# Clamping by a maximum along pairs, and a column copied instead of multiplied

## The chip, the cores and the metric

The kernel runs on all 8 cores of one Trainium2 chip; two cores share each of the 4 sequences, and each works on 640 tokens by itself. The metric is the device time of the slowest core, in microseconds.

## The reference, cut to what matters

An RWKV block comes first and is left out here. Then come 6 layers of windowed attention with a gated feed-forward block, in fp32. What matters is that half of the features of each token come from the token ahead, and that each head of q and k is divided by its clamped norm.

```python
def shift_tokens(t):
    a, s = jnp.split(t, 2, -1)
    s = jnp.pad(s, ((0, 0), (1, 0), (0, 0)))[:, :-1]
    return jnp.concatenate([a, s], -1)

def l2norm(t):
    return t / jnp.maximum(jnp.linalg.norm(t, axis=-1, keepdims=True), 1e-12)

for i in range(DEPTH):      # 6 layers, 16 heads of 64, window of 32 tokens
    x = attn_layer(shift_tokens(x), Wqkv[i], q_scale[i], k_scale[i], Wo[i]) + x
    x = ffn_layer(shift_tokens(x), ln_g[i], ln_b[i], W1[i], b1[i], W2[i], b2[i]) + x
```

## The kernel before

Each core carries 5 tiles of 128 tokens through 6 layers, 30 tile steps, in a pipeline in which one round holds the projection of tile s, the scores of tile s-1, the values of s-2, the output of s-3 and the feed-forward block of s-4. A round takes about 18 us. Each engine has one queue of instructions, in a fixed order, and semaphores tie the queues together. The input of a tile is turned by TensorE into PSUM (`turn_input`), together with one column from the token ahead; VectorE then copies it into a high part (`split_input`) and a rest (`split_low`), shifting one half by a column as it reads. The sums of squares are added by VectorE, clamped by VectorE (`squared_norms`) and raised to the power -0.5 by GpSimd (`inverse_norms`), whose queue has the rotation of k (`rotate_k`) ahead of it. TensorE's projections take the high part first and the rest last.

Of the kernel before, what the change touches and what calls it, by code (L numbers as in the profile page):

```python
# [20 lines left out]
F32R = mybir.dt.float32r  # L21
ALU = mybir.AluOpType
ACT = mybir.ActivationFunctionType
AX = mybir.AxisListType.X

P = 128
B, T, C = 4, 1024, 128
CORES = 8
NT = 5
# [27 lines left out]
def build(nc, x, carry, rw_par, wkT, wvT, wrT, woT, wkeyT, wrecT, wvalT, wqkv, qk_rows, wo, l_par, w1, w2b,  # L57
          rot, turns, mask, out):
    with ExitStack() as ctx:
        def sb(name, shape, dt=F32):  # L60
            return ctx.enter_context(nc.sbuf_tensor(name, shape, dt))

        def sem(name):
            return ctx.enter_context(nc.semaphore(name))

        def heads(ap):
            return ap.rearrange("p (h d) -> p h d", d=DH)
# [1 line left out]

        x_tok = sb("x_tok", [P, NT, 2, C // 2])  # L70
        x_rows = x_tok[:].rearrange("p t a c -> p t (a c)")
        none_before = sb("none_before", [P, C // 2])
        x_in = sb("x_in", [P, NT, C])
        turn_sb = sb("turn_sb", [P, P])
        ident = turn_sb[:]
# [88 lines left out]
        with ExitStack() as rctx:  # L164
# [66 lines left out]
            with nc.Block() as block:  # L231
# [14 lines left out]

                @block.gpsimd
                def _(pool):
                    nc.gpsimd.memset(none_before[:], 0.0)
                    nc.gpsimd.memset(neghalf[:], -0.5)  # L250
                    nc.gpsimd.memset(epscol[:], EPS)
                    nc.gpsimd.memset(hT[:, 0:1], 0.0)
                    nc.gpsimd.memset(h2T[:, 0:1], 0.0)
                    nc.gpsimd.memset(pre_pp[:, 0:1], NEVER)
                    nc.gpsimd.memset(aa[:, 0:1], 0.0)
                    nc.gpsimd.memset(bb[:, 0:1], 0.0).then_inc(consts_set, 1)
                    pool.wait_ge(consts_set, 1)
                    for h in range(2):
                        tiles = slice(h * HT, (h + 1) * HT)
                        rstd_of(pool, mv[:, tiles], ve[:, tiles], rstd[:, tiles], HT, R["aggr"], R["var"], R["rstd"], h + 1)  # L260

                    nc.gpsimd.memset(fh[:], 1.0).then_inc(consts_set, 1)

                    pool.wait_ge(R["outw"], 1)
                    pool.wait_ge(R["sr"], 1)
                    pool.wait_ge(R["aa"], 1)
                    for q, group in enumerate(GROUPS):
                        cols = cols_of(group)
                        after = slice(PRE + cols.start, PRE + cols.stop)
                        nc.gpsimd.tensor_tensor(num[:, cols], outw[:, 0, cols], aa[:, after], ALU.mult).then_inc(R["num"], 1)  # L270
                        pool.wait_ge(R["num"], q + 1)
                        pool.wait_ge(R["e2v"], 1)
                        nc.gpsimd.tensor_tensor(num[:, cols], num[:, cols], e2v[:, cols], ALU.add).then_inc(R["num2"], 1)
                        pool.wait_ge(R["num2"], q + 1)
                        nc.gpsimd.tensor_tensor(num[:, cols], num[:, cols], sr[:, cols], ALU.mult).then_inc(R["y"], 1)

                    for n in (3, 5):
                        for q, group in enumerate(GROUPS):
                            tiles = tiles_of(group)
                            rstd_of(pool, mv[:, tiles], ve[:, tiles], rstd[:, tiles], len(group), R["aggr"], R["var"], R["rstd"], q + n)  # L280
                    pool.wait_ge(const_loaded, 2 * 16)
                    pool.wait_ge(qk_loaded, 16)
# [254 lines left out]

        xs_hi = sb("xs_hi", [P, 2, P])  # L540
        xs_lo = sb("xs_lo", [P, 2, P])
        k_tok = sb("k_tok", [P, 2, INNER])
        sq = sb("sq", [P, INNER])
        ss = sb("ss", [P, 2, HEADS])
        rn_q = sb("rn_q", [P, 2, HEADS])
        rn_k = sb("rn_k", [P, HEADS])
        rot_q = sb("rot_q", [P, 2, INNER])
# [1 line left out]
        kT = sb("kT", [P, PAIRS, WIN + MAIN])  # L549
        v_win = sb("v_win", [P, 2, NW, PAIRS, DH])  # L550
        v_tok = sb("v_tok", [P, 3, 2, PAIRS, DH])
        qT = sb("qT", [P, PAIRS, P])
        mx = sb("mx", [P, HEADS])
        off = sb("off", [P, HEADS])
# [17 lines left out]
        zrs = sb("zrs", [P, NT, 1])  # L572

        x_turned = sem("x_turned")
        xs_high = sem("xs_high")
        xs_split = sem("xs_split")
        k_done, q_done, v_done = ([sem(f"{n}_done{h}") for h in range(2)] for n in "kqv")
        k_read, v_read = ([sem(f"{n}_read{h}") for h in range(2)] for n in "kv")
        q_squared = [sem(f"q_squared{h}") for h in range(2)]
        q_rotated = [sem(f"q_rotated{h}") for h in range(2)]  # L580
        ss_ready = [sem(f"ss_ready_{n}") for n in "qk"]
        ss_clamped = [sem(f"ss_clamped_{n}") for n in "qk"]
        rn_ready = [sem(f"rn_ready_{n}") for n in "qk"]
# [39 lines left out]
        fn_ps = bank[6][:, 3 * P:4 * P]  # L623
        lin_ps = bank[6][:, 0:3 * P].rearrange("p (c t) -> p c t", t=P)
        ffn_ps = bank[6][:, 0:P]
        xs_ps = bank[6][:, HALF - P - 1:HALF]
        gate_ps = bank[7][:, 0:3 * P].rearrange("p (c t) -> p c t", t=P)
        wo_ps = bank[7][:, 3 * P:4 * P]
        turn_ps = (bank[2], bank[3])
# [7 lines left out]
        def wait_tile(eng, s, g):  # L637

            if g >= 0:
                eng.wait_ge(s, g + 1)  # L640
# [32 lines left out]
        with nc.Block() as block:  # L673
# [48 lines left out]
            def _(pool):  # L722
                def inverse_norms(g, w):
                    wait_tile(pool, ss_clamped[w], g)
                    wait_last(pool, (kn_ready, g - 1) if w else (exp_ready, g - 2))
                    to = rn_k[:] if w else rn_q[:, g % 2, :]
                    nc.gpsimd.tensor_tensor(to, ss[:, w, :], neghalf[:], ALU.pow).then_inc(rn_ready[w], 1)  # L727

                def rotate_k(g):
                    wait_tile(pool, kn_ready, g)  # L730
# [9 lines left out]
                    i = scale_table(nc.gpsimd, 0, n)  # L740
                i.then_inc(tab_first, 1)
                nc.gpsimd.memset(x1[0:1, 0, 2, :], 0.0)
                nc.gpsimd.memset(kT[:, :, 0:WIN], 0.0)
                nc.gpsimd.memset(v_win[:, :, 0], 0.0).then_inc(halo_zero, 1)
                for n in range(2, 4):
# [118 lines left out]
            @block.vector  # L864
            def _(dve):

                def squared_norms(g, w):
                    for h in range(2):
                        wait_tile(dve, (q_squared, k_read)[w][h], g)
                    wait_tile(dve, rn_ready[w], g - 1)  # L870
                    nc.vector.tensor_reduce(ss[:, w, :], heads(sq[:]), AX, ALU.add).then_inc(ss_ready[w], 1)  # L871
                    wait_tile(dve, ss_ready[w], g)
                    nc.vector.tensor_scalar(ss[:, w, :], ss[:, w, :], 1e-24, None, ALU.max).then_inc(ss_clamped[w], 1)  # L873

                def rotate_q(g, h):
                    wait_tile(dve, (q_done[0], q_squared[1])[h], g)
# [71 lines left out]
                    wait_tile(dve, f_out, e)  # L948
                    nc.vector.tensor_tensor(x_rows[:, e % NT, :], x1_rows[:, e % NT, :], ffn_ps, ALU.add).then_inc(f_added, 1)

                SHIFTED = (slice(DH, P), slice(1, P + 1)), (slice(0, DH), slice(0, P))

                def split_input(n):
                    wait_tile(dve, x_turned, n)
                    for h in range(2):
                        wait_tile(dve, v_done[h], n - 2)
                    for rows, cols in SHIFTED:
                        i = nc.vector.tensor_copy(xs_hi[rows, n % 2, :].bitcast(F32R), xs_ps[rows, cols])
                    i.then_inc(xs_high, 1)

                def split_low(n):
                    wait_tile(dve, xs_high, n)
                    for rows, cols in SHIFTED:
                        i = nc.vector.tensor_tensor(xs_lo[rows, n % 2, :].bitcast(F32R), xs_ps[rows, cols], xs_hi[rows, n % 2, :],
                                                    ALU.subtract)
                    i.then_inc(xs_split, 1)

# [64 lines left out]
            def _(pe):  # L1032
# [58 lines left out]
                def project(g, what, h):  # L1091
                    wait_tile(pe, xs_high, g)
                    b = layer(g) % 2
                    if g % NT == 0:
                        pe.wait_ge(w_split, 3 * layer(g) + (1, 0, 2).index(what) + 1)
                    done = (q_done, k_done, v_done)[what][h]
                    col = what * INNER + h * HALF
                    for x_, w_ in ((xs_hi, w_hi), (xs_hi, w_lo), (xs_lo, w_hi)):
                        if x_ is xs_lo:
                            wait_tile(pe, xs_split, g)  # L1100
                        i = nc.tensor.matmul(bank[h][:], x_[:, g % 2, :].bitcast(F32R),  # L1101
                                             w_[:, b, col:col + HALF].bitcast(F32R),
                                             start=w_ is w_hi and x_ is xs_hi, stop=x_ is xs_lo)
                    i.then_inc(done, 1)
# [77 lines left out]
                def turn_input(n):  # L1182
                    wait_tile(pe, f_added, n - NT)
                    wait_tile(pe, xs_split, n - 1)
                    t = n % NT
                    before = x_tok[:, t - 1, 0, :] if t else none_before[:]
                    nc.tensor.matmul(xs_ps[0:DH, 0:1], before, ident[:, P - 1:P], start=True, stop=True, skip_group_check=True)
                    nc.tensor.matmul(xs_ps[:, 1:P + 1], x_tok[:, t].rearrange("p a c -> p (a c)"), ident, start=True, stop=True,
                                     is_transpose=True, skip_group_check=True).then_inc(x_turned, 1)

                for s in STEPS:
                    if tile(s):
# [136 lines left out]
```

## Time and profile before

| | before |
|---|---|
| median of 3 runs | 647.63 us (646.65 to 650.57) |
| the profiled execution's own time | 648.67 us |
| its span, slowest core | 646.9 us (cores from 641.7 to 646.9) |
| TensorE busy | 565.7 us, 87% |
| VectorE busy | 542.3 us, 84% |
| ScalarE busy | 505.5 us, 78% |
| GpSimd busy | 468.2 us, 72% |
| granted TensorE clock, mean by core | 0.936 to 0.946 |

The profile page's chain of work that ended last, followed back from the last instruction, gives these shares of the span, by engine and then by line:

```profile
PE 62%; ACT 11%; DVE 9%; issue 4%; DMA 2%; POOL 1%; SPq 0%; DVEq 0%; POOLq 0%; ACTq 0%
PE bank L1038 20%; PE bank L1101 17%; ACT prob L831 9%; PE bank L1164 7%; PE sim L1140 5%; PE bank L1152 5%; PE bank L1077 4%; DVE mx L890 3%; DVE fh L943 2%; DVE off L897 2%; PE bank L1179 2%; DMA w_whole<-wqkv 1%; ACT qT L770 1%; PE sim L1123 1%; PE bank L1159 1%
```

PE is TensorE, PEld its weight loads, DVE VectorE, ACT ScalarE, POOL GpSimd; L873 is line 873 of the kernel before. Busy time is not the same as time on the chain.

### The profile page before, as it was taken

How to read it: one execution, taken by the hardware profiler on the slowest of the kernel's cores; microseconds unless marked ns; L12 is line 12 of the kernel's file. 1: busy time of each engine (PE TensorE's matmuls, PEld its weight loads, DVE VectorE, ACT ScalarE, POOL GpSimd, SP SyncE). 2: the span in 40 equal slices, each digit the busy share in tenths (PEclk: the TensorE clock that was granted, in tenths of full speed). 3: DMA queues.
4: the chain of work that ended last, by engine and by line, in shares of the span. 5: the costliest groups of instructions: out<-in, count | busy, mean ns of one | idle time of the engine just before them, and what ended most of it. 6: DMA issues, size and time to landing. Idle time of an engine off the chain costs nothing.

```text
span 646.9 us, 25920 instructions; the slowest of 8 cores (641.7 to 646.9 us)
## 1 busy us (share of the span) xinstructions
PE 565.7 (87%) x10721; PEld 471.6 (73%) x10721; DVE 542.3 (84%) x1014; ACT 505.5 (78%) x1121; POOL 468.2 (72%) x273
## 2 busy tenths in 40 slices
PE   3246787999999999999999999999999999998773
PEld 2035566788878878888888888788888888887762
DVE  6986576899989979999989999799899999898642
ACT  2513485798989978999989999889999899996710
POOL 2043787688788897778898878987788888887101
PEclk9759687999999989999999999999999999997886
DMA  8111142332243332342522333423335222221100
GB/s 234 55 32 40 45 112 73 77 94 68 62 110 102 92 94 59 79 125 71 170 71 61 110 99 89 115 56 93 101 75 167 69 62 71 69 67 33 44 8 18
DMA packets 42019, 52.95 MB, mean 82 GB/s; under 512 B 11312, under 2 KB 23472, under 8 KB 41904
## 3 DMA queue, kind: packets, MB, share of 16 engines
q1 hardware_dynamic: 40656, 50.64, 29.1%
q8 instruction: 86, 1.41, 0.9%
q10 hardware_dynamic: 1248, 0.66, 0.5%
q14 instruction: 29, 0.24, 0.1%
HBM read 19.30 MB, written 0.33 MB: 30 GB/s over the span
## 4 chain that ended last, share of the span: by engine, by line
PE 62%; ACT 11%; DVE 9%; issue 4%; DMA 2%; POOL 1%; SPq 0%; DVEq 0%; POOLq 0%; ACTq 0%
PE bank L1038 20%; PE bank L1101 17%; ACT prob L831 9%; PE bank L1164 7%; PE sim L1140 5%; PE bank L1152 5%; PE bank L1077 4%; DVE mx L890 3%; DVE fh L943 2%; DVE off L897 2%; PE bank L1179 2%; DMA w_whole<-wqkv 1%; ACT qT L770 1%; PE sim L1123 1%; PE bank L1159 1%
## 5 line engine op out<-in xcount | busy, mean ns | idle before, releaser
L831 ACT ACTIVATE prob<-sim,off,rn_q 128x64 f32<-128x64 f32 x480 | 145.4, 440 | 18.1 <-DVE off L897 17.2
L666 POOL TENSOR_TENSOR rot_k<-k_tok,tab 128x1024 f32<-128x1024 f32 x30 | 71.3, 2376 | 59.3 <-DVE k_tok L885 59.3
L727 POOL TENSOR_TENSOR rn_k<-ss,neghalf 128x16 f32<-128x16 f32 x30 | 90.5, 3015 | 19.5 <-DVE ss L873 19.5
L1101 PE MATMUL bank<-w_hi,xs_hi 128*128 128x512 f32 x180 | 87.2, 485 | 10.3 <-DVE rot_q L668 6.2
L727 POOL TENSOR_TENSOR rn_q<-ss,neghalf 128x16 f32<-128x16 f32 x30 | 87.4, 2913 | 0.1
L871 DVE TENSOR_REDUCE ss<-sq 128x16 f32<-128x1024 f32 x60 | 71.0, 1184 | 10.7 <-ACT sq L795 10.7
L737 POOL TENSOR_TENSOR rot_k<-rot_k 128x1024 f32<-128x1024 f32 x30 | 71.6, 2387 | 2.4
L1101 PE MATMUL bank<-w_hi,xs_lo 128*128 128x512 f32 x180 | 73.1, 406 | 0.0
L1101 PE MATMUL bank<-w_lo,xs_hi 128*128 128x512 f32 x180 | 72.9, 405 | 0.0
L668 POOL TENSOR_TENSOR rot_k<-k_tok,tab 128x1024 f32<-128x1024 f32 x30 | 72.2, 2408 | 0.0
L1038 PEld LDWEIGHTS bank<-turn_sb,rot_q 128*128 128x128 f32 x480 | 61.4, 154 | 7.0 <-issue 3.3
L1038 PE MATMUL bank<-turn_sb,rot_q 128*128 128x128 f32 x480 | 64.7, 294 | 1.9 <-DVE o_tok L912 1.9
L1152 PE MATMUL bank<-wo_sb,oT 128*128 128x128 f32 x480 | 61.6, 282 | 0.0
L1152 PEld LDWEIGHTS bank<-wo_sb,oT 128*128 128x128 f32 x480 | 56.0, 192 | 2.7
L1077 PE MATMUL bank<-v_win,pT 64*32 64x64 f32 x3840 | 50.1, 224 | 6.4 <-issue 5.6
L1164 PE MATMUL bank<-fnT,w_sb 128*128 128x128 f32 x360 | 53.3, 289 | 1.8 <-ACT fnT L822 1.8
L1077 PEld LDWEIGHTS bank<-v_win,pT 64*32 64x32 f32 x3840 | 40.6, 105 | 19.4 <-issue 17.6
L918 DVE COPY oT<-bank 128x512 f32<-128x512 f32 x60 | 41.1, 686 | 15.3 <-PE bank L1038 13.6
L770 ACT ACTIVATE qT<-bank 128x512 f32<-128x512 f32 x60 | 38.8, 646 | 17.9 <-PE bank L1038 17.7
L1140 PE MATMUL sim<-kT,qT 64*32 64x64 f32 x3840 | 51.7, 224 | 1.0 <-issue 1.0
L1101 PEld LDWEIGHTS bank<-w_hi,xs_hi 128*128 128x128 f32 x180 | 35.7, 199 | 19.4 <-DVE rot_q L668 6.9
L1164 PEld LDWEIGHTS bank<-fnT,w_sb 128*128 128x128 f32 x360 | 47.8, 203 | 2.8 <-ACT fnT L822 2.7
(154 smaller groups left out, 1371.3 us busy)
## 6 DMA issues: line engine op xcount, KB each, us to landing
v_win<-v_tok SPq DMA_DIRECT2D x180, 128.0 KB, 2.5
w_whole<-wqkv SPq DMA_DIRECT2D x18, 512.0 KB, 4.7
v_win<-v_tok SPq DMA_DIRECT2D x108, 64.0 KB, 2.0
wo_sb<-wo SPq DMA_DIRECT2D x6, 512.0 KB, 5.0
w_sb<-w SPq DMA_DIRECT2D x6, 384.0 KB, 5.2
w_sb<-w2b SPq DMA_DIRECT2D x6, 192.0 KB, 4.8
x<-x SPq DMA_DIRECT2D x30, 31.8 KB
qk_sb<-qk_rows SPq DMA_DIRECT2D x6, 128.0 KB, 4.1
```

Source lines behind the costliest of these rows:

```text
L666: eng.tensor_tensor(heads(dst[:, 0, :]), heads(src), tab[:, b, n, t, :].unsqueeze(1).to_broadcast([P, m, DH]), ALU.mult)
L668: i = eng.tensor_tensor(dst[:, 1, :].rearrange("p (h a d) -> p h a d", a=2, d=DH // 2), swapped, tab[:, b, n + 1, t, :].rearrange("p (a d) ...
L727: nc.gpsimd.tensor_tensor(to, ss[:, w, :], neghalf[:], ALU.pow).then_inc(rn_ready[w], 1)
L737: nc.gpsimd.tensor_tensor(rot_k[:, 0, :], rot_k[:, 0, :], rot_k[:, 1, :], ALU.add).then_inc(rotk_ready, 1)
L831: i = nc.scalar.activation(prob[:, h, :], sim[:, h % 2, (h // 2) * KEYS:(h // 2 + 1) * KEYS], ACT.Exp, bias=off[:, h:h + 1], scale=rn_q[:, ...
L871: nc.vector.tensor_reduce(ss[:, w, :], heads(sq[:]), AX, ALU.add).then_inc(ss_ready[w], 1)
L1038: last = nc.tensor.matmul(turn_ps[dst][:, m * P:(m + 1) * P], src, ident, start=a == 0, stop=a == len(parts) - 1, is_transpose=True)
L1077: last = nc.tensor.matmul(turn_ps[e][q, i * DH:(i + 1) * DH], pT[rows, i, q], v_win[rows, a % 2, w, i, :], start=True, stop=True, skip_gro ...
L1101: i = nc.tensor.matmul(bank[h][:], x_[:, g % 2, :].bitcast(F32R), w_[:, b, col:col + HALF].bitcast(F32R), start=w_ is w_hi and x_ is xs_hi ...
L1140: last = nc.tensor.matmul(sim[q, h, i * KEYS:(i + 1) * KEYS], qT[feat, i, q], kT[feat, i, keys], start=False, stop=True, skip_group_check= ...
L1152: last = nc.tensor.matmul(wo_ps, oT[:, i, :], wo_sb[:, layer(f) % 2, i, :], start=i == 0, stop=i == PAIRS - 1)
L1164: i = nc.tensor.matmul(to[:, c, :], w1_sb[:, layer(f) % 2, part, c * P:(c + 1) * P], fnT[:], start=True, stop=True)
```

## The change

Two things are changed. The clamp is no longer a maximum with a constant: the sums are written to the first of two places, the second holds the bound, set once, and VectorE takes the maximum along the pair into a tile of its own (`sc`). And TensorE no longer produces the column of the token ahead: the high and the low tiles have one more column in front, which VectorE copies from the last column of the tile before (or from zeros for the first tile of a layer), and the half of the features that is not shifted is written one column further on.

```diff
-        none_before = sb("none_before", [P, C // 2])
...
-                    nc.gpsimd.memset(none_before[:], 0.0)
...
-        xs_hi = sb("xs_hi", [P, 2, P])
-        xs_lo = sb("xs_lo", [P, 2, P])
+        xs_hi = sb("xs_hi", [P, 2, 1 + P])
+        xs_lo = sb("xs_lo", [P, 2, 1 + P])
...
-        ss = sb("ss", [P, 2, HEADS])
+        ss = sb("ss", [P, 2, HEADS, 2])
+        sc = sb("sc", [P, 2, HEADS])
...
+        no_token = sb("no_token", [P, 1])
...
-        xs_ps = bank[6][:, HALF - P - 1:HALF]
+        xs_ps = bank[6][:, HALF - P:HALF]
...
-                    nc.gpsimd.tensor_tensor(to, ss[:, w, :], neghalf[:], ALU.pow).then_inc(rn_ready[w], 1)
+                    nc.gpsimd.tensor_tensor(to, sc[:, w, :], neghalf[:], ALU.pow).then_inc(rn_ready[w], 1)
...
+                nc.gpsimd.memset(ss[:, :, :, 1], 1e-24).then_inc(least_set, 1)
...
+                dve.wait_ge(least_set, 1)
+
+                nc.vector.memset(no_token[:], 0.0).then_inc(xs_halo, 1)
+                dve.wait_ge(xs_halo, 1)
...
-                    nc.vector.tensor_reduce(ss[:, w, :], heads(sq[:]), AX, ALU.add).then_inc(ss_ready[w], 1)
+                    nc.vector.tensor_reduce(ss[:, w, :, 0], heads(sq[:]), AX, ALU.add).then_inc(ss_ready[w], 1)
                     wait_tile(dve, ss_ready[w], g)
-                    nc.vector.tensor_scalar(ss[:, w, :], ss[:, w, :], 1e-24, None, ALU.max).then_inc(ss_clamped[w], 1)
+                    nc.vector.tensor_reduce(sc[:, w, :], ss[:, w], AX, ALU.max).then_inc(ss_clamped[w], 1)
...
                 def split_input(n):
+                    for h in range(2):
+                        wait_tile(dve, v_done[h], n - 2)
+                    wait_tile(dve, xs_split, n - 1)
+                    for x_ in (xs_hi, xs_lo):
+                        first = x_[0:DH, n % 2, 0:1].bitcast(F32R)
+                        if n % NT:
+                            i = nc.vector.tensor_copy(first, x_[0:DH, (n - 1) % 2, P:].bitcast(F32R))
+                        else:
+                            i = nc.vector.tensor_copy(first, no_token[0:DH, :])
+                    i.then_inc(xs_halo, 1)
                     wait_tile(dve, x_turned, n)
-                    for h in range(2):
-                        wait_tile(dve, v_done[h], n - 2)
-                    for rows, cols in SHIFTED:
-                        i = nc.vector.tensor_copy(xs_hi[rows, n % 2, :].bitcast(F32R), xs_ps[rows, cols])
+                    own, moved = (slice(DH, P), slice(0, P)), (slice(0, DH), slice(1, 1 + P))
+                    for rows, cols in (own, moved):
+                        i = nc.vector.tensor_copy(xs_hi[rows, n % 2, cols].bitcast(F32R), xs_ps[rows, :])
...
-                        i = nc.tensor.matmul(bank[h][:], x_[:, g % 2, :].bitcast(F32R),
+                        i = nc.tensor.matmul(bank[h][:], x_[:, g % 2, 0:P].bitcast(F32R),
...
-                    t = n % NT
-                    before = x_tok[:, t - 1, 0, :] if t else none_before[:]
-                    nc.tensor.matmul(xs_ps[0:DH, 0:1], before, ident[:, P - 1:P], start=True, stop=True, skip_group_check=True)
-                    nc.tensor.matmul(xs_ps[:, 1:P + 1], x_tok[:, t].rearrange("p a c -> p (a c)"), ident, start=True, stop=True,
-                                     is_transpose=True, skip_group_check=True).then_inc(x_turned, 1)
+                    nc.tensor.transpose(xs_ps, x_tok[:, n % NT].rearrange("p a c -> p (a c)"), ident).then_inc(x_turned, 1)
```

## Rows read from the trace of the kernel before

**Rows 1.** Chain that ended last, near 325 us: start us, us, what.

```profile
324.78 0.21 PE bank L1187 x2
```

**Rows 2.** Timeline, 306.9 to 315.8 us: start us, us, engine, line, operation.

```profile
306.99 2.41 POOL L668 TENSOR_TENSOR rot_k<-k_tok,tab 128x1024 f32<-128x1024 f32 x1
...
307.53 0.59 DVE L958 CAST xs_hi<-bank 64x128 fp32r<-64x128 f32 x2
...
309.48 2.39 POOL L737 TENSOR_TENSOR rot_k<-rot_k 128x1024 f32<-128x1024 f32 x1
...
309.82 0.48 PE L1101 MATMUL bank<-w_hi,xs_hi 128*128 128x512 f32 x1
...
310.58 1.32 DVE L873 TENSOR_SCALAR ss<-ss 128x16 f32<-128x16 f32 x1
...
315.55 0.17 DVE L873 TENSOR_SCALAR ss<-ss 128x16 f32<-128x16 f32 x1
```

**Rows 3.** VectorE's groups by line: count | busy us, mean ns | idle us before.

```profile
L873 DVE TENSOR_SCALAR ss<-ss 128x16 f32<-128x16 f32 x60 | 39.4, 657 | 2.1
```

More of the change, by code:

```diff
@@ L574, in build @@
         x_turned = sem("x_turned")
+        xs_halo = sem("xs_halo")
         xs_high = sem("xs_high")
@@ L580, in build @@
         q_rotated = [sem(f"q_rotated{h}") for h in range(2)]
+        least_set = sem("least_set")
         ss_ready = [sem(f"ss_ready_{n}") for n in "qk"]
@@ L949, in add_ffn @@
                     nc.vector.tensor_tensor(x_rows[:, e % NT, :], x1_rows[:, e % NT, :], ffn_ps, ALU.add).then_inc(f_added, 1)
-                SHIFTED = (slice(DH, P), slice(1, P + 1)), (slice(0, DH), slice(0, P))
                 def split_input(n):
-                    wait_tile(dve, x_turned, n)
                     for h in range(2):
                         wait_tile(dve, v_done[h], n - 2)
-                    for rows, cols in SHIFTED:
-                        i = nc.vector.tensor_copy(xs_hi[rows, n % 2, :].bitcast(F32R), xs_ps[rows, cols])
+                    wait_tile(dve, xs_split, n - 1)
[6 more added lines that the diff above has]
+                    i.then_inc(xs_halo, 1)
+                    wait_tile(dve, x_turned, n)
+                    own, moved = (slice(DH, P), slice(0, P)), (slice(0, DH), slice(1, 1 + P))
+                    for rows, cols in (own, moved):
+                        i = nc.vector.tensor_copy(xs_hi[rows, n % 2, cols].bitcast(F32R), xs_ps[rows, :])
                     i.then_inc(xs_high, 1)
@@ L962, in split_low @@
                     wait_tile(dve, xs_high, n)
-                    for rows, cols in SHIFTED:
-                        i = nc.vector.tensor_tensor(xs_lo[rows, n % 2, :].bitcast(F32R), xs_ps[rows, cols], xs_hi[rows, n % 2, :],
+                    own, moved = (slice(DH, P), slice(0, P)), (slice(0, DH), slice(1, 1 + P))
+                    for rows, cols in (own, moved):
+                        i = nc.vector.tensor_tensor(xs_lo[rows, n % 2, cols].bitcast(F32R), xs_ps[rows, :], xs_hi[rows, n % 2, cols],
                                                     ALU.subtract)
```

## The prediction

> Where the change acts the kernel is bound by TensorE, which holds 62% of the chain of waits and is 87% busy; VectorE, 84% busy, is close behind. The change takes out two TensorE passes per tile that the chain contains, 0.21 us [rows 1]. If they are on the chain in all 30 tiles, that is 6.3 us. The turned tile stays as it was.
>
> The clamp itself looks expensive, but mostly it waits: unhindered it takes 0.17 us, while the one that begins at 310.58 ends at 311.90, just after GpSimd's addition ends at 311.87 [rows 2]. With a mean of 657 ns, the 60 clamps hold some 29 us above 0.17 us each [rows 3]. The additions and maxima along an axis show no such stretching beside GpSimd, so the new maximum should take about 0.2 us and VectorE gains nearly a microsecond per tile. Little of this reaches the end: GpSimd takes up the clamped sums only after its own addition, and VectorE's next work waits for TensorE. I count 1 us.
>
> Added are two one-column copies per tile ahead of the copy that begins at 307.53, some 0.3 us together at the cost of short VectorE work. TensorE takes the high part only at 309.82, 1.7 us after it is done at 308.12 [rows 2], so 0.3 us disappear in that slack; I count 1 us for its neighbours. The sum is 647.6 - 6.3 - 1 + 1, about 641.5; some of the TensorE time will meet other waits, so 642.5.
>
> The strongest way to the other side: the copies, with one input and both ends in SBUF like the clamp, wait as the clamp did, for GpSimd's product that runs from 306.99 to 309.40. Then the high part comes near 310.2 and the low part after 311, TensorE waits 0.4 to 0.9 us per tile, 12 to 27 us in all, and the time is about 656 us. No row shows a copy of one column, so this stays nearly as likely as the main case.
>
> I predict 642.5 us, with a range of 636 to 660. Chances: faster by over 1% 0.35, within 1% 0.33, slower by over 1% 0.32.

## The result and the profile after

The changed kernel took 650.22 us (median of 20 runs) against 647.62 us for the kernel before (20 runs); the ratio is 1.0038, with a 95% interval of 1.0021 to 1.0056. It is a little slower, by 1.4 to 3.6 us. In some executions (3 of the 20 of either kernel) the cores of a die were granted a lower TensorE clock (in one of them 0.80 beside 0.94) and took up to 7% longer; all ratios, and the medians called undisturbed, leave these out.

| | before | after |
|---|---|---|
| median | 647.62 us | 650.22 us |
| profiled execution's own time | 648.67 us | 649.49 us |
| span of its slowest core | 646.9 us | 647.7 us |
| TensorE busy | 565.7 us | 562.2 us |
| VectorE busy | 542.3 us | 518.2 us |
| the 60 clamps | 39.4 us | 11.2 us |
| VectorE's waits for TensorE ahead of its copy of the turned values | 13.6 us | 37.4 us |

The first row below is the page's busy time after, the next two are its chain, by engine and by line:

```profile
PE 562.2 (87%) x10661; PEld 463.6 (72%) x10661; DVE 518.2 (80%) x1075; ACT 504.1 (78%) x1121; POOL 468.4 (72%) x273
...
PE 30%; DVE 6%; ACT 5%; POOL 4%; issue 2%; DMA 1%; DVEq 0%; POOLq 0%; ACTq 0%
PE bank L1055 9%; PE bank L1118 7%; ACT prob L834 4%; PE bank L1181 4%; PE bank L1169 3%; PE sim L1157 3%; PE bank L1094 2%; DVE mx L898 2%; DVE fh L951 1%; POOL rot_k L739 1%; POOL rot_k L668 1%; POOL rot_k L670 1%; PE bank L1196 1%; DVE off L905 1%; ACT qT L773 1%
```

The chain's shares add up to 48% of the span only: it breaks off on its way back, so its shares are not to be set beside those of before. Both busy times fell as intended, and the time did not follow.

VectorE's groups after (count | busy us, mean ns | idle us ahead, and what ended it), answering to [rows 3]:

```profile
L926 DVE COPY oT<-bank 128x512 f32<-128x512 f32 x60 | 41.2, 686 | 37.4 <-PE bank L1055 37.4
...
L881 DVE TENSOR_REDUCE sc<-ss 128x16 f32<-128x32 f32 x60 | 11.2, 187 | 2.1
```

The clamps gave 28 us back, and VectorE spends 24 of them waiting for TensorE ahead of its copy of the turned values, which is the next instruction behind the clamp of q in 27 of 30 tiles. The one-column copies, by line (shortest/median/longest in ns, then first and last start in us):

```profile
L967 DVE CAST xs_hi<-xs_hi x24: 134/135/138, 75.9 to 573.7; 64x1 fp32r<-64x1 f32 x24
L967 DVE CAST xs_lo<-xs_lo x24: 132/135/138, 75.9 to 573.7; 64x1 fp32r<-64x1 f32 x24
```

None waited: on the eight cores the 60 copies took 130 to 146 ns each. (The half written one column further on, `moved` in the diff, is the half that is shifted; the half of a token itself, `own`, begins at the first column.) What did get longer is the start of the attention part. The timeline of the kernel after:

```profile
62.06 1.67 POOL L143 TENSOR_TENSOR tab<-rot_sb,qk_sb 128x320 f32<-128x320 f32 x2 [1.36 <-POOLq L230]
62.08 0.45 PE L1202 MATMUL bank<-turn_sb,x_tok 128*128 128x128 f32 x1 [4.83 <-PEq L230]
...
63.76 0.12 POOL L745 MEMSET ss<- 128x32 f32 x1
...
63.94 0.06 DVE L872 MEMSET no_token<- 128x1 f32 x1 [2.60 <-POOL ss L745]
64.03 0.14 DVE L969 CAST xs_hi<-no_token 64x1 fp32r<-64x1 f32 x1
...
64.27 0.59 DVE L974 CAST xs_hi<-bank 64x128 fp32r<-64x128 f32 x2
...
64.91 0.79 PE L1118 MATMUL bank<-w_hi,xs_hi 128*128 128x512 f32 x1 [2.39 <-DVE xs_hi L974]
```

And the same place in the kernel before:

```profile
61.27 1.67 POOL L144 TENSOR_TENSOR tab<-rot_sb,qk_sb 128x320 f32<-128x320 f32 x2 [1.36 <-POOLq L231]
...
61.90 0.59 DVE L958 CAST xs_hi<-bank 64x128 fp32r<-64x128 f32 x2 [1.36 <-PE bank L1188]
...
62.55 0.79 PE L1101 MATMUL bank<-w_hi,xs_hi 128*128 128x512 f32 x1 [0.68 <-DVE xs_hi L958]
```

VectorE now stands until GpSimd, behind its first two tables, has set the bounds, and TensorE waits 2.39 us for its first projection instead of 0.68. From the start of the first normalised tile (`x_tok`) to the first copy of the projected k (`k_tok`) it is 5.62 us before and 7.08 us after (each the mean of the eight cores, from the start times in the traces): 1.46 us, paid once.

### The profile page after: what moved, and what is told of

Read it like the earlier page. It is cut to its first block and busy times, and to the rows that moved or that the text cites. A ratio compares the mean times of both kernels' runs of the same rounds, so it can differ in the third digit from the quotient of the medians.

```text
span 647.7 us, 25861 instructions; the slowest of 8 cores (640.9 to 647.7 us)
## 1 busy us (share of the span) xinstructions
PE 562.2 (87%) x10661; PEld 463.6 (72%) x10661; DVE 518.2 (80%) x1075; ACT 504.1 (78%) x1121; POOL 468.4 (72%) x273
## 5 line engine op out<-in xcount | busy, mean ns | idle before, releaser
L834 ACT ACTIVATE prob<-sim,off,rn_q 128x64 f32<-128x64 f32 x480 | 145.0, 440 | 18.3 <-DVE off L905 17.1
L729 POOL TENSOR_TENSOR rn_k<-sc,neghalf 128x16 f32<-128x16 f32 x30 | 90.6, 3018 | 21.1 <-DVE sc L881 21.1
L729 POOL TENSOR_TENSOR rn_q<-sc,neghalf 128x16 f32<-128x16 f32 x30 | 87.3, 2910 | 0.1
L926 DVE COPY oT<-bank 128x512 f32<-128x512 f32 x60 | 41.2, 686 | 37.4 <-PE bank L1055 37.4
L1055 PEld LDWEIGHTS bank<-turn_sb,rot_q 128*128 128x128 f32 x480 | 59.2, 153 | 10.8 <-issue 10.3
L1157 PEld LDWEIGHTS sim<-kT,qT 64*32 64x32 f32 x3840 | 42.1, 105 | 10.3 <-issue 7.0
```

What stands on the lines that cost most here:

```text
L729: nc.gpsimd.tensor_tensor(to, sc[:, w, :], neghalf[:], ALU.pow).then_inc(rn_ready[w], 1)
L834: i = nc.scalar.activation(prob[:, h, :], sim[:, h % 2, (h // 2) * KEYS:(h // 2 + 1) * KEYS], ACT.Exp, bias=off[:, h:h + 1], scale=rn_q[:, ...
L1055: last = nc.tensor.matmul(turn_ps[dst][:, m * P:(m + 1) * P], src, ident, start=a == 0, stop=a == len(parts) - 1, is_transpose=True)
L1157: last = nc.tensor.matmul(sim[q, h, i * KEYS:(i + 1) * KEYS], qT[feat, i, q], kT[feat, i, keys], start=False, stop=True, skip_group_check= ...
```

## Why the rounds did not change

The start of the maximum over the scores (`mx`) marks each round. Between consecutive ones, in the kernel before, there lie 17.18 us or 17.8 us, and the same after. For 25 rounds on each of 8 cores (the ramp at both ends left out), counted from the traces:

| rounds of | 17.1 to 17.3 us | 17.3 to 17.7 us | 17.7 to 17.95 us | longer |
|---|---|---|---|---|
| before | 83 | 9 | 86 | 22 |
| after | 78 | 9 | 95 | 18 |

A round of 17.19 us of the kernel before, in its timeline:

```profile
266.92 1.21 DVE L890 TENSOR_REDUCE mx<-sim 128x16 f32<-128x1024 f32 x1
...
268.27 0.17 DVE L897 SCALAR_TENSOR_TENSOR off<-mx,rn_q 128x16 f32<-128x16 f32 x1
...
268.36 1.22 DVE L885 TENSOR_TENSOR k_tok<-k_tok,rn_k 128x1024 f32<-128x1024 f32 x1
268.48 4.85 ACT L831 ACTIVATE prob<-sim,off,rn_q 128x64 f32<-128x64 f32 x16 [0.15 <-DVE off L897]
...
269.66 2.38 POOL L666 TENSOR_TENSOR rot_k<-k_tok,tab 128x1024 f32<-128x1024 f32 x1 [3.05 <-DVE k_tok L885]
...
271.57 0.28 PE L1187 MATMUL bank<-turn_sb,x_tok 128*64 128x1 f32 x2
...
273.78 0.60 ACT L770 ACTIVATE qT<-bank 128x512 f32<-128x512 f32 x1
...
274.49 0.42 PEld L1038 LDWEIGHTS bank<-turn_sb,prob 128*128 128x128 f32 x4 [0.17 <-issue]
274.50 2.40 POOL L737 TENSOR_TENSOR rot_k<-rot_k 128x1024 f32<-128x1024 f32 x1
...
276.94 0.42 PEld L1038 LDWEIGHTS bank<-turn_sb,rot_k 128*128 128x128 f32 x4 [0.18 <-POOL rot_k L737]
...
284.11 1.21 DVE L890 TENSOR_REDUCE mx<-sim 128x16 f32<-128x1024 f32 x1
```

Two paths leave the offset. One goes over ScalarE: exponentials, one copy of v, the copy of the turned q, and TensorE turns the probabilities from 274.49. The other goes over GpSimd: VectorE scales k, GpSimd rotates it in three instructions until 276.90, and TensorE turns it from 276.94. The second is the one that binds: between the two TensorE has work of its own, and still it waits 0.18 us for GpSimd. So the loop reads: maximum, offset, scaling of k, rotation of k, turning of k, then TensorE's queue to the last scores, with no break of over 0.23 us, and the next maximum. Over the short rounds (17.1 to 17.3 us) of the eight cores, the turning of k begins 10.02 us after the maximum, as a median, 0.05 us behind GpSimd's last product, before as well as after; the turning of the probabilities begins 7.58 us after it in the kernel before and 7.49 us in the one after, and the round does not follow. The product of the token ahead ran at 271.57, ahead of TensorE's wait for GpSimd: not in this loop. Nor is the clamp of q.

A round of 17.8 us has GpSimd's `w_lo` in it. In the kernel after:

```profile
299.60 2.35 POOL L139 TENSOR_TENSOR w_lo<-w_whole,w_hi 128x1024 fp32r<-128x1024 f32 x1
299.80 1.21 DVE L898 TENSOR_REDUCE mx<-sim 128x16 f32<-128x1024 f32 x1
...
301.15 0.82 DVE L905 SCALAR_TENSOR_TENSOR off<-mx,rn_q 128x16 f32<-128x16 f32 x1
...
301.90 1.21 DVE L893 TENSOR_TENSOR k_tok<-k_tok,rn_k 128x1024 f32<-128x1024 f32 x1
...
303.20 2.38 POOL L668 TENSOR_TENSOR rot_k<-k_tok,tab 128x1024 f32<-128x1024 f32 x1 [1.25 <-DVE k_tok L893]
...
308.01 2.41 POOL L739 TENSOR_TENSOR rot_k<-rot_k 128x1024 f32<-128x1024 f32 x1
...
309.05 0.19 DVE L881 TENSOR_REDUCE sc<-ss 128x16 f32<-128x32 f32 x1
...
310.46 0.69 DVE L926 COPY oT<-bank 128x512 f32<-128x512 f32 x1 [1.22 <-PE bank L1055]
...
311.17 2.91 POOL L729 TENSOR_TENSOR rn_q<-sc,neghalf 128x16 f32<-128x16 f32 x1
...
314.38 3.08 POOL L729 TENSOR_TENSOR rn_k<-sc,neghalf 128x16 f32<-128x16 f32 x1 [0.30 <-DVE sc L881]
...
317.42 2.35 POOL L139 TENSOR_TENSOR w_lo<-w_whole,w_hi 128x1024 fp32r<-128x1024 f32 x1
317.69 1.21 DVE L898 TENSOR_REDUCE mx<-sim 128x16 f32<-128x1024 f32 x1
```

Here GpSimd is nearly never idle: 1.25 us for the scaled k and 0.30 us for the sums in 17.82 us. The offset (two inputs in SBUF) ends at 301.97, just after `w_lo` ends at 301.95. The clamp of q ends at 309.24, over a microsecond before GpSimd is through with its addition (310.42), so GpSimd has no use for it earlier; VectorE goes on to wait 1.22 us for TensorE. Behind the offset these rounds are like the short ones: the offset ends 2.16 us after the maximum begins in place of 1.52 (medians of the kernel before), the turning of k begins 10.63 us after it in place of 10.02, and the last scores follow 7.1 us later in both.

## The experiments

Theory A: both parts of the change lie off the loops that set a round, and the wait at the start is the loss. Its rivals are named in the expectations. These were written with ScalarE's path (exponentials, turned q) as the loop of the short rounds; the traces speak for GpSimd's, as said above. Medians are of undisturbed runs (their number in brackets), the kernel before on the same chip.

| run | median | before beside it | ratio (95%) |
|---|---|---|---|
| late_wait | 647.32 us (12) | 646.91 us (27) | 1.000 (0.998 to 1.0021) |
| barrier_only | 648.48 us (8) | 646.91 us (27) | 1.0031 (1.0007 to 1.0054) |
| product_at_input | 650.17 us (9) | 646.91 us (27) | 1.0039 (1.0012 to 1.0066) |
| product_at_gate | 657.15 us (4) | 646.91 us (27) | 1.0172 (1.0131 to 1.0213) |
| product_left_out | 647.72 us (11) | 647.62 us (17) | 1.000 (0.9974 to 1.0027) |
| clamp_only | 647.47 us (11) | 647.62 us (17) | 1.0003 (0.9981 to 1.0025) |

### late_wait: the changed kernel with its wait moved

```diff
-                dve.wait_ge(least_set, 1)
-
                 nc.vector.memset(no_token[:], 0.0).then_inc(xs_halo, 1)
...
                     wait_tile(dve, rn_ready[w], g - 1)
+                    if g == 0:
+                        dve.wait_ge(least_set, 1)
```

> The changed kernel, but VectorE waits for the bound only ahead of its first sum of squares, not at the start of the attention part. Theory A (the loss is a start-up wait, and a round's length is set by a loop that neither part of the change touches): VectorE's first copy of the turned input comes about 1.6 us earlier than in the changed kernel, the rounds keep their 17.18 and 17.8 us, and the kernel returns to the kernel before, ratio 0.998 to 1.001. Rival B (the two copies per tile, 0.27 us of VectorE, cost more than TensorE's product gave): the rounds are what costs, so the start does not matter beyond 1.6 us, the ratio stays near 1.002 or above, and rounds longer than 17.18 us are to be seen.

Its timeline at the start:

```profile
62.28 0.45 PE L1202 MATMUL bank<-turn_sb,x_tok 128*128 128x128 f32 x1 [4.83 <-PEq L230]
...
62.77 0.59 DVE L974 CAST xs_hi<-bank 64x128 fp32r<-64x128 f32 x2 [0.15 <-PE bank L1202]
...
63.41 0.79 PE L1118 MATMUL bank<-w_hi,xs_hi 128*128 128x512 f32 x1 [0.68 <-DVE xs_hi L974]
```

TensorE's wait is back at 0.68 us, the stretch from the first normalised tile to the first copy of k is 5.35 us in place of 7.08, and the kernel is back at the time of the kernel before. Everything else of the change was still in, copies too, and the rounds are those of before (79 of 17.1 to 17.3 us, 91 of 17.7 to 17.95): rival B falls.

### barrier_only: the kernel before with the wait alone

```diff
+        bound = sb("bound", [P, 2 * HEADS])
...
+                nc.gpsimd.memset(bound[:], 1e-24).then_inc(least_set, 1)
                 nc.gpsimd.memset(kT[:, :, 0:WIN], 0.0)
...
+                dve.wait_ge(least_set, 1)
```

> The kernel before, with one thing of the change alone: GpSimd sets a small tile behind its first two tables, and VectorE waits for that at the start of the attention part. Theory A: the first copy of the turned input comes 1.4 to 1.8 us later than before, all later rounds are shifted by that, ratio 1.002 to 1.003. Rival B (copies against product): a wait once at the start is taken up by slack in the ramp, ratio 1.000.

Its timeline at the start:

```profile
64.36 0.59 DVE L963 CAST xs_hi<-bank 64x128 fp32r<-64x128 f32 x2 [2.57 <-POOL bound L745]
...
65.00 0.79 PE L1106 MATMUL bank<-w_hi,xs_hi 128*128 128x512 f32 x1 [1.72 <-DVE xs_hi L963]
```

With the wait alone the ratio is 1.0031, which with late_wait puts the loss on it. The shift at the start was 1.1 us (5.62 to 6.71 us, measured as above), less than the 1.4 us expected at the least; the changed kernel has, beside the wait, its own memset and two copies behind it (63.94 to 64.24). The mean span over cores and undisturbed runs grew by more, from 641.9 to 643.9 us; where the rest of it arises was not found.

### product_left_out: no product, and no copy in its place

In 29 of 30 tiles the column of the token ahead is left out.

```diff
-                    nc.tensor.matmul(xs_ps[0:DH, 0:1], before, ident[:, P - 1:P], start=True, stop=True, skip_group_check=True)
+                    if n == 0:
+                        nc.tensor.matmul(xs_ps[0:DH, 0:1], before, ident[:, P - 1:P], start=True, stop=True, skip_group_check=True)
```

> The kernel before without the one-column product in 29 of the 30 tiles and with nothing in its place, so that the column of the token ahead is left out of the computation. Theory A: TensorE wins 0.21 us in a stretch behind which it waits for ScalarE or GpSimd, the rounds keep 17.18 and 17.8 us, ratio 0.998 to 1.002. Rival C (the recorded prediction's term): 29 times 0.21 us less, 6 us, ratio 0.990.

Nothing was won, and the rounds are those of before (81 short, some 96 of the 17.8 us kind). Idle time of TensorE's weight loads ahead of its turns (us in total, times, longest), first in the kernel before (its core 1), then here (core 0):

```profile
PEld bank L1038 <- issue: 14.8, 33, 2.3
```

```profile
PEld bank L1038 <- issue: 22.1, 58, 2.3
```

The two rows are of different cores. Over all eight, the mean goes from 16.4 us in 40 places to 21.7 us in 53: of the 6.1 us taken out (29 times 0.21), 5.3 stand there again as waiting, 4.7 of them ahead of the turning of q. In the changed kernel the mean is 21.4 us in 53 places: there, too, the time that the product left is idle. Where, the timeline of the run without the product shows:

```profile
266.13 1.17 PE L1077 MATMUL bank<-v_win,pT 64*32 64x64 f32 x96
...
267.23 0.33 PE L1189 MATMUL bank<-turn_sb,x_tok 128*128 128x128 f32 x1
267.42 1.29 DVE L912 TENSOR_TENSOR o_tok<-bank,ri 128x512 f32<-128x512 f32 x2 [0.40 <-PE bank L1077]
...
268.23 1.73 PEld L1038 LDWEIGHTS bank<-turn_sb,rot_q 128*128 128x128 f32 x16 [0.41 <-issue]
```

The turning of q may start only when VectorE has read the values out of the same bank (the first of two instructions from 267.42, 0.68 us); the product had filled that time. What TensorE gains in spite of this it loses at the turning of k, which still begins where GpSimd ends (the table below).

### product_at_input and product_at_gate: one more product, in two places

```diff
                 def turn_input(n):
...
+                    nc.tensor.matmul(xs_ps[0:DH, 0:1], ident[:, 0:DH], ident[:, P - 1:P], start=True, stop=True, skip_group_check=True)
```

```diff
                 def gate(f):
+                    wait_tile(pe, f_xn, f)
+                    nc.tensor.matmul(gate_ps[0:DH, 0, 0:1], ident[:, 0:DH], ident[:, P - 1:P], start=True, stop=True, skip_group_check=True)
```

> The kernel before, with the one-column product ahead of the turned input done twice (the added one reads the identity matrix and its output is overwritten), 0.21 us of TensorE per tile. Theory A: there TensorE waits for ScalarE right afterwards, so the rounds stay at 17.18 and 17.8 us and the ratio is 0.999 to 1.002. Rival C (TensorE's total work sets the time, as the recorded prediction had it): 30 times 0.21 us, 6.3 us more, ratio 1.010.

> The kernel before, with the same additional one-column product, but placed ahead of the feed-forward block's gate products, between TensorE's turning of the probabilities and its last scores (its output is overwritten). Theory A: this stretch of TensorE lies on the loop turned probabilities, scores, maximum, offset, exponentials, turned q, so each round grows by about 0.2 us (17.18 to 17.4), 6 us in all, ratio 1.008 to 1.011. Rival C: also 1.010; the pair with the product at the input tells the two apart. Rival D (the loop is VectorE's or ScalarE's alone): ratio 1.000 here too.

Counted as above, product_at_input has 81 rounds of 17.1 to 17.3 us and 89 of 17.7 to 17.95 us: the rounds are those of the kernel before. At the gate none of the short kind is left; 83 lie between 17.3 and 17.7 us, and 90 of the 17.8 us kind stand where they were. Two rounds with the product at the gate:

```profile
267.94 1.21 DVE L890 TENSOR_REDUCE mx<-sim 128x16 f32<-128x1024 f32 x1
...
285.51 1.21 DVE L890 TENSOR_REDUCE mx<-sim 128x16 f32<-128x1024 f32 x1
...
303.08 1.21 DVE L890 TENSOR_REDUCE mx<-sim 128x16 f32<-128x1024 f32 x1
```

17.57 us each. The short rounds grew by 0.39 us, not by 0.2: the weight loads of the product also stood idle 0.17 us in front of it in 27 tiles (4.5 us in total).

The short rounds, as medians over eight cores, in us after the start of the maximum (at the gate the rounds of 17.3 to 17.7 us):

| kernel | turning of the probabilities begins | GpSimd ends the rotation of k | turning of k begins | round |
|---|---|---|---|---|
| before | 7.58 | 9.97 | 10.02 | 17.19 |
| product left out | 7.50 | 9.96 | 10.01 | 17.18 |
| product at the input | 7.68 | 9.96 | 10.02 | 17.18 |
| product at the gate | 7.57 | 9.97 | 10.02 | 17.59 |

What TensorE does ahead of the turning of k moves the probabilities by up to 0.18 us and the round not at all; what it does behind it lengthens the round. Rivals C and D fall for the rounds: TensorE's work costs in one place and not in the other. That a faster rotation of k would shorten these rounds was not tried.

Two things stayed off. That the rounds with `w_lo` would not grow was not foreseen; it agrees with GpSimd setting those. And product_at_input, with its usual rounds unchanged, was still slower (1.0039), above the range of theory A: the mean span over cores and undisturbed runs was 644.0 us against 641.9. Its profile shows 23 longer rounds of 200, which lie 3.4 us per core above 17.8 us, where the kernel before has 22 with 2.6 us; whether those are the cause was not tried. Nor do the rounds carry all of the 1.0172 at the gate.

### clamp_only: the clamp alone

```diff
-                    nc.vector.tensor_reduce(ss[:, w, :], heads(sq[:]), AX, ALU.add).then_inc(ss_ready[w], 1)
+                    if g == 0:
+                        dve.wait_ge(least_set, 1)
+                    nc.vector.tensor_reduce(ss[:, w, :, 0], heads(sq[:]), AX, ALU.add).then_inc(ss_ready[w], 1)
                     wait_tile(dve, ss_ready[w], g)
-                    nc.vector.tensor_scalar(ss[:, w, :], ss[:, w, :], 1e-24, None, ALU.max).then_inc(ss_clamped[w], 1)
+                    nc.vector.tensor_reduce(sc[:, w, :], ss[:, w], AX, ALU.max).then_inc(ss_clamped[w], 1)
```

The bounds are set by GpSimd and waited for at the first sum of squares, as in late_wait.

> The kernel before with the clamp alone changed to the maximum along pairs, waiting for the bound only at the first sum of squares. Theory A: VectorE's clamps fall from about 39 to 11 us, its waits for TensorE grow by about as much, the rounds keep 17.18 and 17.8 us, ratio 0.998 to 1.001. Rival E (VectorE, 84% busy, is a bound somewhere in each round): at least a quarter of the 28 us returns, ratio 0.989 or below.

VectorE's groups:

```profile
L923 DVE COPY oT<-bank 128x512 f32<-128x512 f32 x60 | 41.2, 686 | 41.6 <-PE bank L1043 41.6
...
L878 DVE TENSOR_REDUCE sc<-ss 128x16 f32<-128x32 f32 x60 | 11.2, 186 | 2.1
```

28 us of VectorE's time were freed, its wait for TensorE grew from 13.6 to 41.6 us, by the same 28, and the time stayed. Rival E falls.

## Why the prediction was wrong

The forecast was 642.5 us, a gain of about 5; the kernel lost 2.6 us. The main cause of the loss is a wait that the change put at the start of the attention part: VectorE may begin only when GpSimd, behind two table products of 1.67 us together, has set the bounds. TensorE's first projection then waits 2.39 us instead of 0.68. With this wait moved to the first sum of squares, and all else of the change left in, the kernel took 647.32 us beside 646.91 us of the kernel before (ratio 1.000, 0.998 to 1.0021); with the wait alone put into the kernel before it took 648.48 us beside 646.91 (1.0031, 1.0007 to 1.0054).

- "If they are on the chain in all 30 tiles, that is 6.3 us": this step, which took TensorE's one-column product for work that the time hangs on, failed. The chain of waits did list the product with 0.21 us, but TensorE has waits behind it that take the time up again: for VectorE, which still reads the values out of the bank that the turned q is to go to, and for GpSimd, which rotates k. With the product left out and nothing in its place the kernel took 647.72 us beside 647.62 us (1.000, 0.9974 to 1.0027), and TensorE's idle time ahead of its turns, as a mean of the eight cores, rose from 16.4 to 21.7 us; in the changed kernel it is 21.4 us. The term is zero. It rested on a share of the whole span, TensorE's 62% of the chain, and not on what TensorE waits for behind the product.
- The start was not priced at all. The text weighed two copies and a clamp per tile and passed over the one new wait that stood ahead of every tile. It is small, but nothing behind it took it up: 1.46 us of the 2.6 can be seen in the trace at that place, the rest only through the two runs with and without the wait.
- The clamp mostly waits for GpSimd, and VectorE gains nearly a microsecond per tile: right. The clamps fell from 39.4 to 11.2 us, and the new form took 185 to 189 ns in all 60 cases, 29 of them begun within a GpSimd instruction. That this happens beside GpSimd's work agrees with the Trainium skill, SBUF — State Buffer, section "Who interferes with whom", by which `tensor_scalar` can contend with GpSimd and `tensor_reduce` on this chip never does.
- "Little of this reaches the end": right, and even the 1 us set down for it was too much. With the clamp alone changed the kernel took 647.47 us beside 647.62 us (1.0003, 0.9981 to 1.0025), and VectorE's wait for TensorE grew by the 28 us that were freed.
- The copies cost 0.3 us per tile that vanish in slack: right; they took 130 to 146 ns each, and with them in, but the wait moved, the ratio was 1.000. The further 1 us set down for their neighbours was not seen.
- The way to the slower side, copies that wait for GpSimd, did not come about: on each of the 8 cores 58 of the 60 copies began while GpSimd was in the middle of a long instruction, and none took more than 146 ns. The kernel became slower for another reason.
- The sum 647.6 - 6.3 - 1 + 1 gives 641.3, not 641.5, and the way to the slower side, 12 to 27 us on top of it, gives 653 to 668 and not "about 656". That the measured time lies between 636 and 660 is luck: the range was drawn that wide for this rival, and neither it nor the main case came about.

What sets a round is a pair of loops, and both run over GpSimd. Most rounds last either 17.18 or 17.8 us, before and after alike. The short ones go from the maximum over the offset, the scaling of k on VectorE and its rotation on GpSimd to the turning of k on TensorE, and from there through TensorE's queue to the last scores. In all variants the turning of k begins 10.01 or 10.02 us after the maximum, 0.05 us behind GpSimd, although the turning of the probabilities ahead of it moves between 7.49 and 7.68 us. Rounds of 17.8 us contain the making of `w_lo`, the low part of the weights, and there GpSimd's queue is nearly full, with 1.55 us of waiting in 17.82. The product of the token ahead lies in front of TensorE's wait for the rotated k. One more such product behind that wait (at the feed-forward gate) lengthened the short rounds from 17.18 to 17.57 us and left the 17.8 us rounds alone; the same product at the turned input, in front of the wait, lengthened neither. The kernel with it at the gate took 657.15 us beside 646.91 (1.0172, 1.0131 to 1.0213).

Open is why the kernel with one more product at the turned input was slower all the same, 650.17 us beside 646.91 (1.0039, 1.0012 to 1.0066). It has no new wait at the start and loses as much as the changed kernel, so a loss of this size can have another source; that the changed kernel's comes from its wait rests on the pair of runs, one without the wait and one with it alone.

## What to carry to other kernels

Before a term per tile is summed up, measure a round: take the distance between two starts of the same instruction, name the loop that fills it, and ask whether the instruction taken out lies in it. Of two paths that meet on one engine, the one that binds is where the engine still waits last; it shows as an offset that stays put when the work ahead of it moves. An engine that is back to back on the chain of waits can still have slack, if what it does next waits for another engine anyway. And a new wait that stands ahead of a pipeline can cost its whole length once, as it did here; put it at the first use.

## What the runs showed of the hardware

- A copy of one column (64 partitions, one fp32 element each) from SBUF to SBUF did not wait for GpSimd: 58 of 60 began within a long GpSimd instruction, and all took 130 to 146 ns. The clamp of 16 elements did wait, in 28 of 60 cases, up to 1.94 us against 0.17 alone. The Trainium skill, SBUF — State Buffer, section "Who interferes with whom", counts copies among the operations that can contend if their operands meet the conditions for the two-port modes; here those of one element did not contend.
- The offset, a product of two SBUF tensors of 16 elements, took 174 ns alone and up to 2073 ns beside GpSimd, in the kernel before. The same section of the Trainium skill says that a VectorE instruction with two SBUF inputs contends with a GpSimd instruction that reads SBUF; the trace agrees.
- One product of a single column costs TensorE 0.21 us in the chain, almost as much as the 0.26 us of a whole turned tile behind it. At the gate it cost 0.39 us per short round, as TensorE's weight loads also stood idle 0.17 us in front of it.
- GpSimd took 2.9 to 3.1 us to raise 16 elements per partition to a power, longer than the 2.4 us of its product of 1024 elements per partition.
